# A 16-layer state-space tower: in slots 21 to 23 the transposes of u*dt are issued behind the sum of states

**Profile.** One profiled execution on the slowest core, in us unless ns is written; L12 is line 12 of the kernel. 1 busy time (PEld: TensorE's weight loads), 2 busy tenths in 40 slices (PEclk: granted clock), 3 DMA queues, 4 the chain that ended last, 5 costly groups with the idle time before them and its releaser, 6 DMA issues.

```text
span 12466.4 us, 203948 instructions
## 1 busy us (share of the span) xinstructions
PE 11136.9 (89%) x64280; PEld 6780.3 (54%) x64368; DVE 10316.1 (83%) x8503; ACT 9708.9 (78%) x20518; POOL 9757.0 (78%) x4959
## 2 busy tenths in 40 slices
PE   4999999999999999999999999999999999978777
PEld 2555555555555555555555555555555555542222
DVE  6888888888888888888888888888888888877777
ACT  5878878878878878878788878788888878856666
POOL 5888888888888888888888888888888888861110
PEclk8999999999999999999999999999999999988898
DMA  2111111111111111111111111111111111110000
GB/s 63 50 50 56 53 48 58 49 50 58 47 54 55 48 53 58 45 56 55 46 57 55 47 54 58 44 58 56 48 53 58 46 52 59 44 39 16 16 15 16
DMA packets 591687, 605.92 MB, mean 49 GB/s; under 512 B 47729, under 2 KB 580898, under 8 KB 590242
## 3 DMA queue, kind: packets, MB, share of 16 engines
q1 hardware_dynamic: 587554, 585.62, 14.6%
q0 software_dynamic: 3072, 6.30, 0.3%
HBM read 568.73 MB, written 10.49 MB: 46 GB/s over the span
## 4 chain that ended last, share of the span: by engine, by line
POOL 39%; PE 22%; issue 22%; DVE 13%; ACT 1%; POOLq 1%; DVEq 0%; DMA 0%; ACTq 0%; SPq 0%
POOL state L605 31%; DVE state L1142 6%; PE b_bank L1472 5%; PE y_bank L1485 4%; POOL exp_t L630 3%; POOL xn_rs L596 2%; PE b_bank L1669 2%; POOL dt_w L619 2%; PE y_bank L1650 2%; PE c_bank L1517 2%; DVE u_buf L1105 2%; POOL gated L612 1%; PE k_bank L1425 1%; PE f_bank L1417 1%; DVE u_buf L1113 1%
## 5 line engine op out<-in xcount | busy, mean ns | idle before, releaser
L605 POOL TENSOR_TENSOR state<-state,c_bc 128x1024 f32<-128x1024 f32 x3072 | 7640.6, 2491 | 1396.3 <-DVE state L1142 1378.9
L1142 DVE TENSOR_TENSOR_SCAN state<-decay,b_bank 128x1024 f32<-128x1024 f32 x3072 | 6991.3, 2279 | 1694.8 <-PE b_bank L1472 1643.9
L848 ACT ACTIVATE decay<-dt_w,ea 128x508 f32<-128x508 f32 x6144 | 4025.5, 708 | 228.8 <-DVE state L1142 194.6
L1472 PE MATMUL b_bank<-d_b,dtu_t 64*128 64x256 f32 x24576 | 3552.6, 408 | 388.2 <-DVE state L1142 159.7
L1485 PEld LDWEIGHTS y_bank<-ident,state 128*128 128x128 f32 x24576 | 2836.1, 143 | 1255.8 <-issue 1118.1
L1485 PE MATMUL y_bank<-ident,state 128*128 128x128 f32 x24576 | 3311.1, 278 | 8.9 <-POOL state L605 7.9
L1472 PEld LDWEIGHTS b_bank<-d_b,dtu_t 64*128 64x128 f32 x24576 | 2158.7, 189 | 1088.9 <-issue 668.9
L861 ACT ACTIVATE d_b<-id,bt 128x64 f32<-128x64 f32 x8192 | 2055.1, 335 | 0.0
L1417 PE MATMUL f_bank<-xn_rs,win 96*128 96x512 f32 x1536 | 895.4, 712 | 143.7 <-POOL xn_rs L596 138.7
L1351 DVE TENSOR_TENSOR d_b<-d_b,b_bank 128x512 f32<-128x512 f32 x1024 | 666.4, 685 | 223.6 <-PE b_bank L1669 194.5
L789 ACT ACTIVATE exp_t<-u_buf 128x512 f32<-128x512 f32 x384 | 239.4, 623 | 637.4 <-DVE u_buf L1105 637.4
(11 more groups left out here) (223 smaller groups left out, 11352.8 us busy)
## 6 DMA issues: line engine op xcount, KB each, us to landing
c_bc<-c_scratch SPq DMA_DIRECT2D x1024, 512.0 KB, 3.7
win<-in_w_in_dram SPq DMA_DIRECT2D x16, 576.8 KB, 4.3
c_scratch<-bct SPq DMA_DIRECT2D x512, 8.0 KB, 1.5
wbk<-in_w_back_dram SPq DMA_DIRECT2D x16, 288.0 KB, 4.0
xn_rs<-dt_w SPq DMA_DIRECT2D x32, 128.0 KB, 2.3
xn_rs<-state SPq DMA_DIRECT2D x32, 128.0 KB, 2.3
xn_rs<-win SPq DMA_DIRECT2D x32, 128.0 KB, 2.3
h_scratch<-c_bc SPq DMA_DIRECT2D x4, 768.0 KB, 3.5
```

Source lines behind the costliest of these rows:

```text
L605: pool.tensor_tensor(s_j, s_j, c_bc[:, QN * q:QN * q + QN, 2 * S * pr:2 * S * (pr + 1)].rearrange("p n (b t) -> p b n t", b=2), ALU.mult). ...
L848: act.activation(decay[:, grp % 3, :, n, 1:S], nd[:, :, 1:S], ACT.Exp, scale=ea[:, a:a + 1]).then_inc(decay_full, 1)
L1142: dve.tensor_tensor_scan(state[:, j % RS, :, :, :].rearrange("p a n t -> p (a n t)"), decay[:, j // 2 % 3, 2 * pr:2 * pr + 2, :, :].rearra ...
L1472: ins = pe.matmul(out_v, dtu_t[rows, i, 2 * pr + h, :], d_b[rows, pr, h, QN * q:QN * q + QN, :], start=True, stop=True)
```

**Timings so far.**

| | before |
|---|---|
| median of 3 runs | 12479.04 us (12472.06 to 12483.54) |
| profiled execution | 12468.17 us, span 12466.4 us |
| mean granted TensorE clock | 0.961 |
| busy share: TensorE matmul, VectorE, ScalarE, GpSimd | 89%, 83%, 78%, 78% |
| chain that ended last, by engine | GpSimd 39%, TensorE 22%, issue 22%, VectorE 13% |
| 3072 `times_c` on GpSimd (L605) | 7640.6 us busy, 2491 ns each |
| 3072 scans on VectorE (L1142) | 6991.3 us busy, 2279 ns each |

**Reference program.**

```python
def mamba_layer(x, p):                       # x: (32, 128, 192)
    h = rmsnorm(x, nw)
    u, z = split(h @ in_w.T)                 # 384 channels each
    u = silu(causal_conv(u, cw, cb))
    dt_r, Bm, Cm = split(u @ xp_w.T)         # 48, 16 states, 16 states
    dt = softplus(dt_r @ dtw.T + dtb)
    # for each time step, channel and state n:
    #   h = exp(dt*A)*h + (dt*u)*B[n];   y = sum over n of h*C[n]
    y = selective_scan(u, dt, -exp(a_log), Bm, Cm, D)
    return x + (y * silu(z)) @ ow.T
```

**Modification.** In TensorE's program the call of `turn_dtu` moves from ahead of `sum_states` to behind it, in slots 21, 22 and 23 of each step that prepares a next one. No instruction is added or left out, and no wait is changed.

```diff
                     if j == 20:
                         y_back(g, 1, first, front)
-                    if front and j >= 21:
-                        turn_dtu(f, j - 21, norm)
                     if j >= 2:
                         sum_states(g, j - 2)
                     elif not first:
                         sum_states(b, SLOTS + j - 2)
+                    if front and j >= 21:
+                        turn_dtu(f, j - 21, norm)
```

**Outcome.** The kernel needs nearly the same time, 0.48% more.

| | before | changed |
|---|---|---|
| median, 5 runs each | 12476.83 us (12471.15 to 12483.54) | 12534.27 us (12530.44 to 12549.34) |
| ratio, 95% interval | | 1.0048, 1.0033 to 1.0063 |
| span of the profiled execution | 12466.4 us | 12534.5 us |
| mean granted TensorE clock | 0.961 | 0.956 |

The account below looks back on a forecast made before the run. GpSimd was taken to set the pace in slots 21 to 23, TensorE to be late only at the loop's jump. 0.55 us over some 63 passes makes 35 us, less a few: 12449 us, 8 in 10 between 12415 and 12500.

Parts of the forecast that it names:

- Inside the loop's pass this is worth nothing: Step end inside the pass: TensorE already waits 2.03 us for GpSimd's scaling before the in-projection; these steps were given nothing.
- the stand of 3.04 us: At the loop's jump, TensorE's wait between slot 23 and drive; expected to go with the jump, so drive comes 0.55 us sooner.
- gain of 35 us: At the loop's jump: drive and in-projection 0.55 us sooner in each of some 63 passes.
- The way to the other side: In-projection inside the pass: longer idle drops the clock, up to 1.3 us per step, 80 us; slower by over 0.2%: 0.14.
- The later copy of the third transposes on ScalarE: ScalarE's copy of the third transposes starts some 0.4 us later, taken to be off the path.

**Why the prediction was wrong.**

**The transposes and the sum change places, and TensorE ends slot 23 about 0.55 us sooner: right.** It was 0.75 us (1.45 us ahead of the start of GpSimd's scaling of x, against 0.70).

**Inside the loop's pass this is worth nothing: right.** GpSimd's scaling is what the in-projection waits for there. These steps took 84.27 us in the mean before and 84.37 after.

**"If the stand of 3.04 us goes with the jump, drive and in-projection come 0.55 us sooner": this is the step that failed.** The stand does not start where the last matmul ends. TensorE resumed 2.23 us behind the scaling's start after the change and 2.33 before, and in one kernel with empty matmuls added, so that work ended only 0.16 us ahead of the scaling, 2.38 us. Three ends of the work, one time of resuming. What TensorE stands for at the jump is, as far as the runs show, a 16 KB packet of the instruction queue, behind whose end it resumes about 1.7 us later in every kernel (medians 1.66 to 1.74). That packet is there no sooner, and the last wait in front of the jump, for the last product of u*dt from GpSimd, ends at the same place in both orders, 2.28 us ahead of the scaling. When a later wait was put there, 0.83 us ahead of the scaling, resumption moved to 3.27 us behind the scaling's start in the median. That the instructions are asked for when that wait ends fits all these runs, but the asking itself was not seen. The Trainium skill (Runtime: NRT & Kernel Launch, section Instruction fetch mechanics) says that a taken branch whose target isn't held forces a fetch of the target's page, in blocks of 16 KiB; the packets seen here agree in size and place.

So the gain of 35 us did not exist, and the sooner end of the work was turned into a longer stand, 3.68 us instead of 3.04.

**The main cause of the loss is TensorE's clock behind that longer stand.** The kernel took 12534.3 us instead of 12476.8, where 12449 was forecast. The time at 1.2 GHz within the tower grew from 563 to 689 us. Work takes about twice as long in it, so half of the 126 us, 63 us, is what it can cost, and the tower grew by 67 us. Of these, 61 lie in the steps that begin at the loop's jump, 47 of them by longer or more frequent stretches at the lower clock, and 6 in the others. At the same stretch of lower clock nothing is lost: the steps inside the pass with a short one took 84.24 us in both kernels. Before the change the clock stayed at 2.4 GHz over 9 of 62 jumps, and their steps took 83.4 us instead of 86.5; after it over none, and in 11 the clock stayed down longer, with steps of 88.3 us. The test that shows the cause: with 0.8 us of matmuls whose result nobody uses added behind the transposes, and nothing else of the change undone, the stand was 3.04 us again, the time at 1.2 GHz 587 us, and the kernel took 12482.5 us against 12481.0 for the one before the change. With 1.46 us of them it took 12327.4 us and had 229 us at 1.2 GHz, though TensorE resumed no sooner. With a wait at the same place instead of work, it took 12668.6 us and had 881, but there TensorE also resumed 1 us later. That the stand at the jump alone brings the fall is not shown: the empty matmuls shortened TensorE's idle time inside the pass too, and with only the transposes of slots 21 and 22 moved the clock fell ahead of the stand in 59 of 62 jumps. The Trainium skill (TensorE: Matmul & The Clock Gate, section HAM oscillation — how this bites in real kernels) describes the clock falling in each wait of a loop and charges half of the lower clock's time. Here it fell in 53 of 62 jumps before the change and in all after it. The half agrees roughly for the change (63 for 67 us) and for the 1.46 us of empty matmuls (167 for 143), and not with only slots 21 and 22 moved (125 for 21).

**The way to the other side was the right one, sized and placed wrong.** The forecast itself gave the clock nothing. As its rival the prediction named it, at 80 us, 12525 us in all with the gain of 35 us kept, and with a chance of 0.14: the in-projection inside the pass was to take up to 1.3 us longer in each of 64 steps. It took 2.49 us against 2.50 in the pass that was read, and over all passes 2.73 against 2.59 in the mean: it ran at the lower clock almost throughout (3.7 us and more) in 10 of 63 steps instead of 2. So the mechanism was right there, and its 80 us came to 6. The loss sits at the jump instead, 61 us in the steps that begin there. For the jump the prediction took the 3.78 us of one pass as they stood and gave it no loss. One pass stood for 62, of which 9 had no fall before the change, and the fall could also become longer.

**A smaller part is not fully explained.** In 12 of 61 jumps of the changed kernel two instruction packets ran at once, 1.9 us each, and TensorE resumed at 3.81 us instead of 2.24; before there was none. Such jumps' steps took 87.9 us against 86.6 for the rest. At the same stretch of lower clock the difference makes 14 of the 61 us; in 4 of the 12 the clock also stayed down longer. Moving the transposes of slot 23 alone gave 5 such jumps and cost 37 us, moving those of slots 21 and 22 alone gave none and cost nothing, both together 12 and 57 us. The number goes with how far ahead of the scaling TensorE's last matmul ends: none in the three kernels with 0.70 us or less, 3 with 0.80, and 5 to 19 in the four with 1.45, among them the one with a wait added behind that matmul (19). What places the second packet, and why kernels with the same 1.45 us differ so much, stays open.

**The later copy of the third transposes on ScalarE costs nothing: right.** The kernels with empty matmuls keep it and lose nothing, and at the usual stretch of lower clock, with one packet, the step behind the jump took 86.43 us after the change and 86.46 before.

**What to carry to other kernels.**

An engine's earlier finish is a gain only if what it waits for next comes sooner as well; look for the last wait in its queue ahead of a jump, not for the end of its last instruction. Where TensorE then stands for two to four microseconds in each pass, closing gaps ahead of the stand lengthens it, and the work behind it can pay at the lower clock. Here 1.46 us of empty matmuls in the stand made the changed kernel 155 us faster than the kernel before the change. Read the granted clock behind such a stand over all passes before judging by one.

**What the runs showed of the hardware.**

The clock's fall is not the same in every pass of the same loop: in the kernel before, 9 of 62 jumps had none, and the step behind each was 3 us shorter (83.4 us against 86.5). A fall is free where it lands on idle time or on work with slack: with the transposes of slots 21 and 22 moved alone the clock was at 1.2 GHz for 814 us against 563, the sum in slot 23 took 1.91 us instead of 1.04, and the kernel's time did not change. A matmul of 384 fp32 columns on the full array took 0.81 us at 2.4 GHz, and two of 512 and 256 columns 1.46 us together, each in two pieces. With two of the 512 KB loads from HBM held back, the instruction packet at the jump came sooner, and TensorE resumed 1.81 us behind the scaling's start instead of 2.24 in the jumps with one packet.
